# Graph network megakernel: lower-digit-only counting pass, blocks without a queue drain, one preparation block, relation one-hots inside the first node pass

### What does this kernel compute?

```
edge_index = jnp.stack([src, dst])
x = _layernorm(x + _L0_gnn_ref(...))   # mean of neighbours @ W_l.T, + x @ W_r.T, relu
x = _layernorm(x + _L1_gnn_ref(...))   # two relational convolutions, 16 relations, block-diagonal
x = _layernorm(x + _L2_gnn_ref(...))   # (x @ W + b)[col] averaged per row: the list sorted by src
x = _layernorm(x + _L3_gnn_ref(...))   # graph convolution, then attention over edges and self loops
```

### Which lines change?

**Counting.** The counting loop of `lo` makes only the one-hot of the lower byte, and PE sums it with one matmul against ones. From these 256 totals per list come `base_lo` and the start of the ranking loop. The upper one-hot and the two matmuls into `pn` move into the ranking loop, and the chain to `base_hi` and `end_row` moves behind it. SP's writes and reads of the node ends move to the block of `hi`, behind the loads of its records.

**Drain.** Every block is opened with `no_gpsimd_drain=True`.

**Preparing.** Both lists are prepared in one block: all six loads are issued at once, DVE does one list after the other, ACT makes the two broadcast copies `sameC` and `samenC`. The subtraction of V becomes part of two later instructions, and two copies that nobody reads are gone.

**Relation one-hots.** Their block is gone. The first node pass (kind "sage", n0) does them: 3 edge tiles with each of batches 0 to 64, and 5 with the last, as stages `mark` on DVE, `spin` on PE and `keep` on ACT. n0's PSUM takes 6 banks and theirs the other 2.

```diff
@@ sort_pass, DVE
                             for t, j in ORDER:
                                 k = j * TURNS + t
                                 dve.wait_ge(hot_used[k].sem, hot_used[k].at(i))
-                                dve.tensor_scalar(hot_upper[:, k, :], iota[:, :], dig_upper[:, j, bass.ds(i * TURNS + t, 1)], None, ALU.is_equal)
                                 one_hot(i, t, j, count_hot_ready)
                         dve.wait_ge(pe_step.sem, pe_step.at(1))
+                        link(dve, dve.tensor_copy(total[:, :, :], ph[:, 0, 1, :].rearrange("p (j d) -> p j d", j=LISTS)))
+                        for j in range(LISTS):
+                            link(dve, dve.tensor_tensor_scan(base_lo[:, j, :], ones[:, 0:1].broadcast_to([P, D]), total[:, j, :], 1.0, ALU.mult, ALU.add))
+                        link(dve, dve.tensor_tensor(base_lo[:, :, :], base_lo[:, :, :], total[:, :, :], ALU.subtract))
+                        marks["base"] = chain.base
...
+                                if not digit:
+                                    dve.tensor_scalar(hot_upper[:, k, :], iota[:, :], dig_upper[:, j, bass.ds(i * TURNS + t, 1)], None, ALU.is_equal)
+                                one_hot(i, t, j, hot_ready)
@@ sort_pass, PE
-                                for h in range(2):
-                                    ins = pe.matmul(pn[:, j, h * 256:(h + 1) * 256], hot_upper[:, k, h * P:(h + 1) * P], hot[:, k, :], start=False, stop=False)
-                                ins.then_inc(hot_used[k].sem, 1)
+                                pe.matmul(ph[:, 0, 1, j * D:(j + 1) * D], onesb[:, :], hot[:, k, :], start=False, stop=False).then_inc(hot_used[k].sem, 1)
...
                             for j in range(LISTS):
                                 k = j * TURNS + t
+                                if not digit:
+                                    for h in range(2):
+                                        pe.matmul(pn[:, j, h * 256:(h + 1) * 256], hot_upper[:, k, h * P:(h + 1) * P], hot[:, k, :], start=False, stop=False)
                                 pe.wait_ge(rank_ready[k].sem, rank_ready[k].at(i + 1))
                                 pe.matmul(ph[:, j, 0, 0:D], restb[:, :], hot[:, k, :], start=False, stop=True, skip_group_check=True).then_inc(hot_used[k].sem, 1)
@@ every block
-                block = tmp.enter_context(nc.Block())
+                block = tmp.enter_context(nc.Block(no_gpsimd_drain=True))
@@ prepare, now prepare_both: DVE
-                    link(dve, dve.tensor_copy(sameC[:, :, :], o.same[:, :].rearrange("p (a t) -> p a t", a=1).broadcast_to([P, C, T])))
-                    link(dve, dve.tensor_copy(samenC[:, :, :], samen[:, :].rearrange("p (a t) -> p a t", a=1).broadcast_to([P, C, T])))
+                    dve.wait_ge(act_step.sem, act_step.at(2 * z + 2))
...
-                    link(dve, dve.tensor_tensor(fwd[:, :], fwd[:, :], flat(V), ALU.subtract))
...
-                    link(dve, dve.tensor_scalar(f1[:, :], fw[:, C - 1, :], 1.0, None, ALU.max))
+                    link(dve, dve.tensor_scalar(f1[:, :], fw[:, C - 1, :], -1.0, 1.0, ALU.add, ALU.max))
@@ prepare_both: ACT
+                    for (o, src_dram, name, with_rel), w in zip(lists, work):
+                        act.wait_ge(chain.sem, w.marks["same"])
+                        for to, of in ((w.sameC, o.same), (w.samenC, w.samen)):
+                            act.copy(to[:, :, :], of[:, :].rearrange("p (a t) -> p a t", a=1).broadcast_to([P, w.C, T])).then_inc(act_step.sem, 1)
@@ node_pass, PE
+                        def spin(i, s, n, pp, r):
+                            other = one_kept[(s - 2) % BSLOTS]
+                            pe.wait_ge(other.sem, other.at(i + (s >= 2)))
+                            pe.wait_ge(one_ready[s].sem, one_ready[s].at(i + 1))
+                            for q in range(relation_tiles(n)):
+                                last = pe.transpose(rel_ps[0:96, s % 2, q * P:(q + 1) * P], rel_one[:, s, q, :], identb[:, :])
+                            last.then_inc(one_turned[s].sem, 1)
+                        if kind == "sage":
+                            batches(pe, (1, multiply), (2, turn), (0, spin))
@@ node_pass, ACT
+                    def keep(i, s, n, pp, r):
+                        act.wait_ge(one_turned[s].sem, one_turned[s].at(i + 1))
+                        m = relation_tiles(n) * P
+                        act.copy(rel_hot[:, bass.ds(n * (PART * P), m)], rel_ps[0:96, s % 2, 0:m]).then_inc(one_kept[s].sem, 1)
+                    if kind == "sage":
+                        batches(act, (3, copy_out), (1, deviate), (0, normalise), (0, store), (0, keep))
@@ node_pass, DVE
+                    def mark(i, s, n, pp, r):
+                        dve.wait_ge(one_turned[s].sem, one_turned[s].at(i))
+                        for q in range(relation_tiles(n)):
+                            last = dve.tensor_scalar(rel_one[:, s, q, :], rel_iota[:, :], ed.rel[:, bass.ds(n * PART + q, 1)], None, ALU.is_equal)
+                        last.then_inc(one_ready[s].sem, 1)
+                    if kind == "sage":
+                        work = [(1, mark)] + work
```

More of the change, by code:

```diff
@@ new lines, in prepare_both @@
+                class Work:
+                    pass
+                work = []
+                for z, (o, src_dram, name, with_rel) in enumerate(lists):
+                    w = Work()
+                    w.C = C = RELS + 1 if with_rel else 1
+                    w.prv, w.rec, w.nxt = (sb(n + name, [P, T, 4], F32, tmp) for n in ("prv_", "cur_", "nxt_"))
+                    w.diag = sb("diag_" + name, [P, 2, P], F32, tmp)
+                    w.f1, w.f2, w.samen, w.end, w.inhead, w.intail = (
+                        sb(n + name, [P, T], F32, tmp) for n in ("f1_", "f2_", "samen_", "end_", "inhead_", "intail_"))
+                    w.back = sb("back_" + name, [P, P], F32, tmp)
+                    w.sameC, w.samenC, w.V = (sb(n + name, [P, C, T], F32, tmp) for n in ("sameC_", "samenC_", "V_"))
+                    w.fwd, w.bwd = (sb(n + name, [P, C * T], F32, tmp) for n in ("fwd_", "bwd_"))
+                    w.runs = sb("runs_" + name, [P, 2, C], F32, tmp)
+                    w.ph = tmp.enter_context(nc.psum_tensor("ph_" + name, [P, 2, 512], F32))
+                    w.pc = tmp.enter_context(nc.psum_tensor("pc_" + name, [P, 2, 512], F32))
+                    w.marks = {}
+                    work.append(w)
@@ new lines, in prepare_both, with counted @@
+                for z in range(2):
+                    load[z].close(48)
+                def counted(dve, z):
+                    (o, src_dram, name, with_rel), w = lists[z], work[z]
+                    C, rec, prv, nxt, f1, f2, samen, end, inhead, intail, back, diag = (
+                        w.C, w.rec, w.prv, w.nxt, w.f1, w.f2, w.samen, w.end, w.inhead, w.intail, w.back, w.diag)
+                    sameC, samenC, V, fwd, bwd, runs, ph, pc, marks = w.sameC, w.samenC, w.V, w.fwd, w.bwd, w.runs, w.ph, w.pc, w.marks
+                    dve.wait_ge(load[z].sem, load[z].base)
@@ L670, in _ @@
                     link(dve, dve.memset(samen[:, T - 1:T], 0.0))
+                    marks["same"] = chain.base
                     link(dve, dve.tensor_scalar(inhead[:, :], key, first, None, ALU.is_equal))
@@ L1123, in multiply @@
                                 last.then_inc(product[g].sem, 1)
-                        batches(pe, (0, multiply), (1, turn))
+                        def spin(i, s, n, pp, r):
[7 more added lines that the diff above has]
+                            batches(pe, (1, multiply), (2, turn), (0, spin))
+                        else:
+                            batches(pe, (0, multiply), (1, turn))
                 @block.scalar
```

201 lines of the change are left out of this document (79 added, 122 removed).

### What does the profiler show before the change?

One profiled execution on the slowest core, in us unless ns is written; L12 is line 12 of the kernel. 1 busy time (PEld: TensorE's weight loads), 2 busy tenths in 40 slices (PEclk: granted clock), 3 DMA queues, 4 the chain that ended last, 5 costly groups with the idle time before them and its releaser, 6 DMA issues. The chain is left out here.

```text
span 6915.7 us, 99690 instructions
## 1 busy us (share of the span) xinstructions
PE 4409.3 (64%) x20439; PEld 3137.6 (45%) x20439; DVE 4441.0 (64%) x12135; ACT 2635.3 (38%) x6623; POOL 4700.4 (68%) x4787
## 2 busy tenths in 40 slices
PE   5755455279798898988989989400006891004988
PEld 1211111057687676776767767300005771003666
DVE  6755455577687885557867766455434666665776
ACT  0133222155465322333225555344442333333555
POOL 0377677447677786777877757677676776776664
PEclk9755555579899999999999999755558996557999
DMA  1000000037799456996559986688777995556998
GB/s 19 6 2 2 6 2 2 8 106 204 250 309 309 143 144 210 305 305 201 144 184 394 394 320 204 212 304 303 242 211 245 310 312 156 156 151 241 362 352 290
DMA packets 559141, 1385.87 MB, mean 200 GB/s; under 512 B 162837, under 2 KB 321234, under 8 KB 559042
## 3 DMA queue, kind: packets, MB, share of 16 engines
q0 software_dynamic: 206240, 498.61, 25.2%
q1 hardware_dynamic: 296066, 578.31, 24.9%
q10 hardware_dynamic: 56736, 308.03, 10.9%
HBM read 913.84 MB, written 470.69 MB: 200 GB/s over the span
## 5 line engine op out<-in xcount | busy, mean ns | idle before, releaser
L1090 POOL DMA_INDIRECT in_n<-seg_d,ends_d x1955 | 1902.8, 973 | 722.9 <-issue 584.7
L1134 ACT COPY xT_n<-ps_n 128x512 f32<-128x512 f32 x975 | 509.1, 595 | 1487.9 <-PE ps_n L1107 1487.9
L1120 PE MATMUL ps_n<-w_g,xT_n 128*128 128x256 f32 x3128 | 766.0, 396 | 50.2 <-DVE u_n L1210 49.4
L1147 ACT ACTIVATE u_n<-u_n,scale_n 128x256 f32<-128x256 f32 x1564 | 796.6, 596 | 1.9 <-ACT u_n L1147 1.9
L1120 PE MATMUL ps_n<-w_root,xT_n 128*128 128x256 f32 x3128 | 763.3, 395 | 47.3 <-DVE u_n L1229 46.7
L1120 PEld LDWEIGHTS ps_n<-w_g,xT_n 128*128 128x128 f32 x3128 | 587.1, 194 | 180.3 <-issue 93.1
L1120 PEld LDWEIGHTS ps_n<-w_root,xT_n 128*128 128x128 f32 x3128 | 585.7, 194 | 174.8 <-issue 94.8
L1229 DVE TENSOR_TENSOR u_n<-ps_n,in_n 128x512 f32<-128x512 f32 x588 | 402.3, 684 | 400.0 <-DMA in_n<-seg_d,ends_d 269.8
L611 POOL DMA_INDIRECT sorted_lo<-outrec_lo,to_lo x400 | 383.2, 958 | 322.8 <-ACT to_lo L549 287.4
L1107 PE MATMUL ps_n<-ident,in_n 128*128 128x128 f32 x3910 | 487.1, 275 | 124.3 <-DVE in_n L1190 60.2
L1107 PEld LDWEIGHTS ps_n<-ident,in_n 128*128 128x128 f32 x3910 | 452.8, 142 | 160.1 <-DVE in_n L1190 61.6
(11 more groups left out here) (365 smaller groups left out, 9491.6 us busy)
## 6 DMA issues: line engine op xcount, KB each, us to landing
in_n<-x SPq DMA_DIRECT2D x195, 768.0 KB
in_n<-x SPq DMA_DIRECT2D x130, 780.0 KB
x<-u_n ACTq DMA_DIRECT2D x130, 768.0 KB
y<-u_n ACTq DMA_DIRECT2D x130, 768.0 KB
in_n<-y SPq DMA_DIRECT2D x130, 768.0 KB
seg_d<-acc_e SPq DMA_DIRECT2D x600, 130.0 KB
seg_d<-res_e SPq DMA_DIRECT2D x400, 130.0 KB, 3.1
x<-u_n ACTq DMA_DIRECT2D x65, 780.0 KB
```

The source lines that it names most:

```text
L1090: pool.indirect_dma_start(out=inp[s][0][0:pp, q, :], out_offset=None, in_=ins[0][0][:, :], in_offset=bass.IndirectOffsetOnAxis(ap=o.ends[0 ...
L1120: last = pe.matmul(out_ps[0:pp, g, q * D:(q + 1) * D], xT[:, s % 2, g, z:z + pp], matrix[:, c, :], start=(bias is None and c == 0), stop=( ...
L1134: last = act.copy(xT[:, s % 2, g, 0:m * D], turn_ps[:, g, 0:m * D])
L1147: last = act.activation(u[s][0:pp, q, 0:D], u[s][0:pp, q, 0:D], ACT.Identity, bias=scale[0:pp, s, q, 1:2], scale=scale[0:pp, s, q, 0:1])
```

### How fast was the old version?

| | |
|---|---|
| median of 3 runs | 6907.13 us (6906.45 to 6920.78) |
| the profiled execution | 6917.4 us |
| its span, first to last instruction | 6915.7 us |
| mean granted TensorE clock | 0.788 |
| busy PE / DVE / ACT / POOL | 64% / 64% / 38% / 68% |
| DMA moved | 1385.87 MB, 200 GB/s over the span |

### What was predicted before the run?

DVE was taken to bound counting, POOL ranking and n0. The terms -78.4 - 22.5 + 1 - 60.4 - 17.6 - 46.8 + 2 sum to -222.7 us, giving 6684 us against the 6907.1 median, range 6664 to 6724.

### Did it help?

Faster: a run takes 3.1% less time than it did.

The changed kernel takes 6691.53 us (median of four executions, 6687.54 to 6704.09), the kernel before beside it 6906.79 us: a ratio of 0.9687, with a 95% interval of 0.9669 to 0.9706. That is 215 us less; the prediction gave 6684 us, 223 less, and a range of 6664 to 6724.

What follows compares the result with a forecast made beforehand.

Steps and rivals of the forecast that it cites:

- Counting and its chain: In lo, 400 of 800 counting one-hots go, 78.4 us less, and the chain before ranking shrinks, 22.5 us less.
- the bound of 68: Counting loop of lo: if PE's clock stayed at 0.50, its matmuls would leave 68 us of the 78 gained.
- The ranking loop itself: Ranking loop of lo: POOL's 2.52 us a turn covers the added one-hots and matmuls, so 0 us.
- the rival that one-hots hold up POOL: Ranking loop of lo: each moved one-hot adds its 0.196 us to a scatter, 78 us, total 6762; chance 0.06.
- the row of two that priced it: Profile row of two lowerb matmuls in 0.63 us, one alone 0.407, pricing each added ranking matmul at 0.22 us.
- The chain's rest: End of lo: the chain moved behind ranking sticks out past the last scatter by up to 3.2 us; 1 taken.
- Drain: Ends of lo, hi and e0 to e5: 2 x 6.8 + 6 x 7.8 us, 60.4 less; no gain, chance 0.08.
- Preparing and the relation block: Between hi and e0: joint preparation of both lists 17.6 us less, removed relation one-hot block 46.8 us less.
- n0: First node pass: POOL's 7.70 us a batch still covers all engines; copies behind the last gather add 2 us.
- the case of n0 behind PE: Node pass n0: transposes at 0.407 us make PE need 8.10 us a batch, 26 us more, total 6710; chance 0.12.

Runs made afterwards that it cites:

- E4: Changed kernel with the upper one-hot in the ranking loop of lo reading its numbers from PSUM instead of SBUF; 6694.6 us.
- E8: Changed kernel with each upper one-hot in the ranking loop of lo made a second time into a tile nobody reads; 6697.6 us.
- E10: Changed kernel with the first of VectorE's two sums in n0, n1 and n2 left in PSUM and read there by the second; 6665.5 us.
- E1: Kernel before with one edit: every block opens without the GpSimd queue drain; 6851.9 us, ratio 0.9916.
- E5: Changed kernel with each relation transpose of n0 done six times, same result; 6696.4 us.
- E2: Kernel before with only the edit of sort_pass (counting, ranking loop, chain behind it, node ends in hi), drains as before; 6817.8 us.
- E12: The changed kernel measured once more, unedited; 6691.2 us.

### Why was the prediction right, and where its terms were off?

**Counting and its chain** (-100.9): -100.2, right. PE followed at the 2.4 GHz level (granted clock 1.00), so the bound of 68 was not needed.

**The ranking loop itself** (0): +5.3, mis-sized. That POOL covers the turn was right, no POOL idle time was added. The step that failed is the dismissal of the rival that one-hots hold up POOL: "0.958 against 0.979 shows no such blocking" compared two means, and neither could show it. The 0.979 of n0 was itself made of gathers of 0.95 us and of long ones: 95 of 119 that start under L1232 are over 1.0. And in the ranking loop of before no scatter of the middle starts while VectorE is busy, so its 0.958 says nothing of one that does. The rule of the Trainium skill that the prediction set against the change (SBUF — State Buffer, section "SBUF: two separate sides") held in this kernel for the SBUF one-hots, as E4 and E8 show. E10 shows the same hold-up for an instruction with two SBUF inputs. What the rival's 78 us had wrong was the size: a one-hot costs something only if a scatter starts while it runs, 5.3 us in all and not 0.196 us for each of 400. That the price was so small is luck of the timing, which nothing in the prediction foresaw. The pair of pn matmuls took 0.63 us where nothing cut it short, as the row of two that priced it.

**The chain's rest** (+1): right. From the last scatter of lo to the next block are 3.56 us, where E1, without the chain there, has 2.57.

**Drain** (-60.4): -62.0 in the trace (5.8 + 1 for lo, 6.8, 48.4), -58.6 by the medians of E1. The reading from two distances and the barrier was right in all eight places.

**Preparing and the relation block** (-64.4): -64.9, right. ScalarE's second copy was priced at up to 3.9 us, took 3.02, and was there 5.6 us before DVE needed it:

```profile
1217.10 3.02 ACT L737 COPY samenC_pd<-samen_pd 128x3400 f32<-128x3400 f32 x1
...
1225.68 7.24 DVE L699 TENSOR_TENSOR_SCAN fwd_pd<-sameC_pd,V_pd 128x3400 f32<-128x3400 f32 x1
```

**n0** (+2): -0.3 between these two executions, a difference that n0's own spread hides. From its last gather to the first of e1, where the 2 us were forecast, are 23.8 us, where it was 24.8. The price of 0.19 us a transpose came from another clock level and from single transposes; here it is 0.11. With 0.12 of the chances the case of n0 behind PE was given far too much, as E5 shows: with fifteen more transposes a batch PE still was not the bound.

**The total.** By the medians 215.3 us against 222.7. The ranking loop's 5.3 us are in it, and perhaps 3 of n0. In the two profiles the stages forecast come to 221.1 us; the other 8.8 lie in stages for which nothing was forecast, and that they made up for the ranking loop there is luck. Part of the 10.3 us by which the profile of before stood above its median can be seen: its gathers in n0, n1, n3 and n4 exceed 0.948 us each by 52.1 us in all, against 48.5 in the profile of after, 46.9 in E1, 37.6 in E2 and 43.3 in E12.

### What carries over to other kernels?

Where a block ends with DMAs that POOL issues, read the distance from the last of them to the next block and compare it with a block end at which POOL was idle: the difference is what the end itself costs, and it can be had in one edit. Where POOL is the bound by issuing indirect DMAs, look at the distribution of their lengths and at what VectorE runs at each start, not at the mean; an operand moved from SBUF to PSUM can be worth more than an instruction saved. The price of an instruction is taken from a row at the same clock level and in the same company.

### What did the runs show that was not expected?

An indirect DMA of 0.95 us that starts while VectorE runs an instruction with two SBUF inputs, or a bf16 one-hot from SBUF to SBUF, and more than about 0.05 us behind its start, ends 0.82 or 0.83 us after that instruction, or 0.95 after its own start if this is later. Worked out like that from L1232 and L1277 alone, the lengths of 389 of the 391 gathers in n0 of the kernel before agree within 0.03 us, and so do 382 of 391 after; eight of the other nine start under the relation one-hots and take 0.03 to 0.05 us more. Instructions with one of their inputs in PSUM (L1274, and L505 in E4) hold nothing up: of 104 and 147 DMAs that start under them only the first scatter of E4's loop is over 1.0 us.

One long case stands at the end of lo, where DVE multiplies two SBUF tiles of 1024 columns; in the timeline of E8 the scatter ends 0.91 us after the product:

```profile
684.95 1.22 DVE L537 TENSOR_TENSOR upto<-upto,count 128x1024 f32<-128x1024 f32 x1
685.34 1.74 POOL L616 DMA_INDIRECT sorted_lo<-outrec_lo,to_lo  x1 [0.30 <-issue]
```

In the 13 profiled executions the time of n0, n1, n3 and n4, first to last gather, less what their gathers take above 0.948 us each, lies between 488.5 and 488.6 us in all 52, while the passes themselves lie between 487.4 and 508.0. So what one such pass differs by from another is the length of its gathers. How much of the spread between whole executions comes of this is not shown: the two profiles of the changed kernel, 6687.5 and 6683.9 us, have 48.5 and 43.3 us of such excess. The excess that stays in n3 and n4 (7 to 20 us each) was not worked on.
